# Cross-attention block: the LayerNorm's centering on ScalarE, one combined product on DVE, and a V projection and three slices of Wo in the first iteration

## What was changed

ScalarE now computes mean - y in place (scale -1, bias mean) at steps 21 and 23. GpSimd negates gamma once, and DVE multiplies by rstd and the negated gamma in one instruction, at steps 26 and 29 of an iteration; beta is added by GpSimd one step later, or by DVE in the last iteration. V projection 2 of the first batch and the slices 1 to 3 of Wo leave the prologue and become tasks of iteration 0, at steps 1, 9, 18 and 20. The second half of Wo is loaded into the buffer of y, and the load of the next context half is issued ahead of the stack copies of unit 0.

```diff
+    FIRST = {1: ("V", 2), 9: ("W", "o", 1), 18: ("W", "o", 2), 20: ("W", "o", 3)}
-    LN_STEP = 3 * UNIT
+    GAMMA_STEPS = (3 * UNIT + 2, 3 * UNIT + 5)
-                ("W", "v", 2), ("W", "v", 3), ("K", 3, 0), ("W", "o", 0), ("V", 0), ("W", "o", 1), ("W", "o", 2), ("V", 1),
-                ("W", "o", 3), ("V", 2)]
+                ("W", "v", 1), ("Q", 1), ("W", "v", 2), ("W", "v", 3), ("K", 3, 0), ("W", "o", 0), ("V", 0), ("V", 1)]
...
-        found.update(OUTPUT if not known or b > 0 else {})
+        found.update(OUTPUT if not known or b > 0 else FIRST)
...
+        wo_in = (w_in[:, 3, 0:WO_HALF], y[:])
...
-            load_w("o", Wo)
+            load_wo_half(0)
+            sp.wait_ge(bias_turned, 1)
+            load_wo_half(1)
             sp.wait_ge(task_saved, prologue.index(("Q", 0)) + 1)
+            load_ctx(1, 0)
             fill_stack(0)
-            load_ctx(1, 0)
             load_x(1)
...
# ScalarE
+            def center(q, batch):
+
+                act.wait_ge(mean_ready, 2 * batch + q + 1)
+                nc.scalar.activation(y[0:QP, q], y[0:QP, q], ACT.Identity, bias=mean_var[0:QP, q, 0:1],
+                                     scale=-1.0).then_inc(centered, 1)
...
                         attn_high(u, g_u, after_o)
+                    if has_output(b) and s - 3 in O_STEPS:
+                        center(O_STEPS.index(s - 3), b - 1)
...
# DVE
-            def center(q, batch):
+            def times_gamma(q, batch):
+
+                dve.wait_ge(centered, 2 * batch + q + 1)
                 dve.wait_ge(rstd_ready, 2 * batch + q + 1)
-                nc.vector.tensor_scalar(y[0:QP, q], y[0:QP, q], mean_var[0:QP, q, 0:1], rstd[0:QP, q:q + 1],
-                                        ALU.subtract, ALU.mult).then_inc(centered, 1)
-
-            def gamma_beta(q, batch):
-
-                dve.wait_ge(centered, 2 * batch + q + 1)
-                nc.vector.tensor_tensor(y[0:QP, q], y[0:QP, q], rows["gamma"][0:QP], ALU.mult).then_inc(last_scaled, 1)
-                dve.wait_ge(last_scaled, 1)
+                nc.vector.scalar_tensor_tensor(y[0:QP, q], y[0:QP, q], rstd[0:QP, q:q + 1], rows["gamma"][0:QP],
+                                               ALU.mult, ALU.mult).then_inc(y_scaled, 1)
+
+            def last_beta(q, batch):
+                dve.wait_ge(y_scaled, 2 * batch + q + 1)
                 nc.vector.tensor_tensor(y[0:QP, q], y[0:QP, q], rows["beta"][0:QP], ALU.add).then_inc(last_ready, 1)
...
-                    last = isinstance(b, int) and b == B
-                    wait_for_rstd = 4 if last else 3
-                    if has_output(b) and s - wait_for_rstd in O_STEPS:
-                        center(O_STEPS.index(s - wait_for_rstd), b - 1)
-                        if last and s - wait_for_rstd == O_STEPS[1]:
-                            dve.wait_ge(rows_loaded, 3 * DMA)
-                            gamma_beta(1, b - 1)
+                    if has_output(b) and s in GAMMA_STEPS:
+                        dve.wait_ge(gamma_turned, 1)
+                        times_gamma(GAMMA_STEPS.index(s), b - 1)
+                        if isinstance(b, int) and b == B:
+                            last_beta(GAMMA_STEPS.index(s), b - 1)
...
# GpSimd
-            def times_gamma(q, batch):
-                pool.wait_ge(centered, 2 * batch + q + 1)
-                nc.gpsimd.tensor_tensor(y[0:QP, q], y[0:QP, q], rows["gamma"][0:QP], ALU.mult).then_inc(y_scaled, 1)
...
+            nc.gpsimd.tensor_scalar(rows["gamma"][0:QP], rows["gamma"][0:QP], -1.0, None, ALU.mult).then_inc(gamma_turned, 1)
...
-                        last = isinstance(b, int) and b == B
-                        for q in range(1 if last else 2):
-                            at = O_STEPS[1] + 3 if last else LN_STEP + 2 * q
-                            if s == at:
-                                times_gamma(q, b - 1)
-                            if s == at + 1:
+                        for q in range(2):
+                            if s == GAMMA_STEPS[q] + 1 and not (isinstance(b, int) and b == B):
                                 plus_beta(q, b - 1)
```

More of the change, by code:

```diff
@@ L48, in build @@
     AHEAD, INSIDE, BEHIND = range(3)
+    WO_HALF = DT // 2
     WARM_UP = 8
@@ L102, in build @@
     SPLIT_KINDS = ("ctxT", "xT", "K", "Q", "W")
-    prologue = [("W", "k", 0)] + [("ctxT", i) for i in range(3)] + [("xT", 0), ("xT", 1), ("W", "k", 1), ("W", "k", 2), ("K", 0, 0),
[4 rows of a table removed]
+    prologue = [("W", "k", 0), ("ctxT", 0), ("ctxT", 1), ("ctxT", 2), ("xT", 0), ("xT", 1), ("W", "k", 1), ("W", "k", 2),
[3 rows of a table added]
     PRO = len(prologue)
@@ L156, in tasks_before @@
             return PRO + sum(len(tasks_of(i)) for i in range(b))
-        return PRO - len(OUTPUT) + (len(OWN) + len(NEXT) + len(OUTPUT)) * b
+        return PRO + len(FIRST) - len(OUTPUT) + (len(OWN) + len(NEXT) + len(OUTPUT)) * b
     def splits_before(b):
-        return len([t for t in prologue if t[0] in SPLIT_KINDS]) + len([t for t in {**OWN, **NEXT}.values() if t[0] in SPLIT_KINDS]) * b
+        found = prologue + ([] if isinstance(b, int) and b == 0 else list(FIRST.values()))
+        return len([t for t in found if t[0] in SPLIT_KINDS]) + len([t for t in {**OWN, **NEXT}.values() if t[0] in SPLIT_KINDS]) * b
     def inputs_of(t):
@@ L261, in build @@
         token_high_saved, token_low_saved, split_seen = sem("token_high_saved"), sem("token_low_saved"), sem("split_seen")
-        w_loaded = {w: [sem(f"w{w}{f}_loaded") for f in range(DT if w == "k" else 1)] for w in "qkvo"}
+        w_loaded = {w: [sem(f"w{w}{f}_loaded") for f in range(DT if w == "k" else 1)] for w in "qkv"}
+        wo_loaded = [sem(f"wo{i}_loaded") for i in range(2)]
         bias_loaded, rows_loaded, bias_turned = sem("bias_loaded"), sem("rows_loaded"), sem("bias_turned")
@@ L276, in build @@
         recip_ready, attn_scaled, attn_low_saved = sem("recip_ready"), sem("attn_scaled"), sem("attn_low_saved")
-        last_sums_ready, last_scaled, last_ready = sem("last_sums_ready"), sem("last_scaled"), sem("last_ready")
+        last_sums_ready, last_ready = sem("last_sums_ready"), sem("last_ready")
         stats_ready, mean_ready, centered, bias_ready = sem("stats_ready"), sem("mean_ready"), sem("centered"), sem("bias_ready")
@@ L283, in build @@
         const_ready, resid_ready, var_eps_ready, rstd_ready = sem("const_ready"), sem("resid_ready"), sem("var_eps_ready"), sem("rstd_ready")
+        gamma_turned = sem("gamma_turned")
         y_scaled, y_ready = sem("y_scaled"), sem("y_ready")
@@ L442, in load_w, with load_wo_half @@
             def load_w(w, W):
-                sp.dma_start(w_in[:, "qkvo".index(w)], W.rearrange("(t p) d -> p t d", p=P)).then_inc(w_loaded[w][0], DMA)
+                sp.dma_start(w_in[:, "qkv".index(w)], W.rearrange("(t p) d -> p t d", p=P)).then_inc(w_loaded[w][0], DMA)
+            def load_wo_half(half):
+                rows_in = Wo[P * WO_HALF * half:P * WO_HALF * (half + 1)].rearrange("(t p) d -> p t d", p=P)
+                sp.dma_start(wo_in[half], rows_in).then_inc(wo_loaded[half], DMA)
             def load_wk_rows(f):
-                sp.dma_start(w_in[:, "qkvo".index("k"), f], Wk[P * f:P * f + P]).then_inc(w_loaded["k"][f], DMA)
+                sp.dma_start(w_in[:, "qkv".index("k"), f], Wk[P * f:P * f + P]).then_inc(w_loaded["k"][f], DMA)
             load_wk_rows(0)
@@ L475, in after @@
                     return before + max(tasks[STEP_OF[t]][1] for t in kinds) + 1
+                moved_readers = max((place + 1 for s, (t, place, _) in tasks.items() if isinstance(b, int) and b == 0 and s in FIRST and t[0] == "V"), default=0)
                 def wait_split(t):
@@ L482, in turn_when_free @@
                 def turn_when_free(t):
-                    sp.wait_ge(task_ready, after(LAST_READERS[t]) if t in LAST_READERS else before)
+                    sp.wait_ge(task_ready, after(LAST_READERS[t]) if t in LAST_READERS else before + moved_readers)
                     sp.sem_inc(split_seen, 1)
@@ L490, in store_half @@
                 def store_half(q):
-                    if q == 1 and isinstance(b, int) and b == B:
-                        sp.wait_ge(last_ready, 1)
+                    if isinstance(b, int) and b == B:
+                        sp.wait_ge(last_ready, q + 1)
                     else:
@@ L568, in task @@
                 elif kind == "W":
-                    if t[1] == "k" or t[2] == 0:
+                    if t[1] == "o":
+                        pe.wait_ge(wo_loaded[t[2] // WO_HALF], DMA)
+                    elif t[1] == "k" or t[2] == 0:
                         pe.wait_ge(w_loaded[t[1]][t[2]], DMA)
+                    for piece in inside:
+                        scores_keymajor(*piece)
+                    rows_in = wo_in[t[2] // WO_HALF][:, t[2] % WO_HALF] if t[1] == "o" else w_in[:, "qkv".index(t[1]), t[2]]
                     for k in range(DT):
```

(2 more changed lines are left out.)

## The program it belongs to

```python
q = (queries @ Wq.T + bq).reshape(B, Nq, HEADS, D_K).transpose(0, 2, 1, 3)
k = (keys @ Wk.T + bk).reshape(B, Nk, HEADS, D_K).transpose(0, 2, 1, 3)
v = (values @ Wv.T + bv).reshape(B, Nk, HEADS, D_K).transpose(0, 2, 1, 3)
att = jnp.einsum('bhqd,bhkd->bhqk', q, k) / np.sqrt(D_K).astype(np.float32)
att = jax.nn.softmax(att, axis=-1)
out = jnp.einsum('bhqk,bhkd->bhqd', att, v)
out = out.transpose(0, 2, 1, 3).reshape(B, Nq, HEADS * D_K)
out = out @ Wo.T + bo
out = queries + out
mean = jnp.mean(out, axis=-1, keepdims=True)
var = jnp.var(out, axis=-1, keepdims=True)
out = (out - mean) / jnp.sqrt(var + 1e-05) * gamma + beta
```

## Where the time went without the edit

| | |
|---|---|
| time before, median of 3 runs | 668.23 us (667.76 to 674.51) |
| profiled execution: its time, its span | 669.29 us, 667.5 us |
| mean granted TensorE clock | 0.978 of full speed |
| PE busy | 628.5 us, 94% |
| DVE busy | 475.5 us, 71% |
| ACT busy | 342.8 us, 51% |
| POOL busy | 479.2 us, 72% |
| chain that ended last | PE 75%, DVE 12%, POOL 8%, issue 4%, ACT 0% |

### Profiler output for the unedited kernel

The page is one execution under the profiler, slowest core; times in us unless marked ns, Lnnn a source line. Parts: engine busy times, 40 slices in busy tenths (PEclk is TensorE's granted clock), DMA queues, the critical chain, the costliest instruction groups (busy, mean ns, idle before and its releaser), DMA issues.

```text
span 667.5 us, 14800 instructions
## 1 busy us (share of the span) xinstructions
PE 628.5 (94%) x5217; PEld 427.1 (64%) x5217; DVE 475.5 (71%) x680; ACT 342.8 (51%) x657; POOL 479.2 (72%) x458
## 2 busy tenths in 40 slices
PE   9989999998999988999899999999899998998893
PEld 7756676666666655766666666666567665664452
DVE  4677778668687665776777776775867766666875
ACT  5524556544656444564565553654465644545470
POOL 9302686858988587685898769785896858787882
PEclk9999999999999988999999998999999998998998
DMA  8377634461365413553135532666036521321010
GB/s 304 107 200 147 145 80 83 124 138 39 92 160 125 104 26 94 135 139 86 28 96 154 142 60 77 135 113 149 11 96 153 96 55 31 96 77 36 1 57 27
DMA packets 96016, 67.04 MB, mean 100 GB/s; under 512 B 69892, under 2 KB 82192, under 8 KB 95952
## 3 DMA queue, kind: packets, MB, share of 16 engines
q1 hardware_dynamic: 95952, 66.16, 40.4%
HBM read 24.52 MB, written 3.67 MB: 42 GB/s over the span
## 4 chain that ended last, share of the span: by engine, by line
PE 75%; DVE 12%; POOL 8%; issue 4%; ACT 0%; POOLq 0%; DVEq 0%
PE ps_task L593 33%; PE ps_task L644 11%; PE ps_scores L604 10%; PE ps_scoresT L628 9%; DVE top L903 4%; PE ps_task L552 4%; POOL pair_sums L1013 3%; PE ps_scores L593 2%; PE ps_task L670 2%; POOL head_sums L1018 2%; DVE y L871 1%; DVE attn_sums L910 1%; DVE y L887 1%; DVE stats L874 1%; POOL head_sums L1021 1%
## 5 line engine op out<-in xcount | busy, mean ns | idle before, releaser
L791 ACT ACTIVATE probsT<-ps_scoresT 125x448 f32<-125x448 f32 x384 | 204.2, 545 | 226.0 <-PE ps_scoresT L628 223.5
L903 DVE TENSOR_REDUCE top<-ps_scores 112x1 f32<-112x750 f32 x256 | 235.8, 928 | 109.9 <-PE ps_scores L604 108.3
L1013 POOL TENSOR_TENSOR pair_sums<-probsT 125x672 f32<-125x672 f32 x122 | 203.2, 1666 | 137.4 <-ACT probsT L791 127.7
L628 PE MATMUL ps_scoresT<-stacks 100*125 100x224 f16 x768 | 135.9, 262 | 0.8 <-ACT probsT L791 0.4
L593 PE MATMUL ps_task<-wvT,ctxT 128*125 128x512 f16 x564 | 135.2, 379 | 0.9 <-DVE parts L859 0.9
L604 PE MATMUL ps_scores<-stacks 96*112 96x512 f16 (+1 forms) x512 | 127.0, 330 | 7.4 <-DVE top L903 4.7
L593 PE MATMUL ps_task<-ctxT,wkT 128*128 128x375 f16 x708 | 132.4, 326 | 0.1
L628 PEld LDWEIGHTS ps_scoresT<-stacks 100*125 100x125 f16 x768 | 94.8, 138 | 40.0 <-ACT probsT L791 4.9
L644 PE MATMUL ps_task<-probsT,v 125*32 125x224 f32 x1488 | 86.9, 379 | 15.0 <-DVE parts L859 14.6
L1018 POOL TENSOR_TENSOR head_sums<-pair_sums 125x224 f32<-125x224 f32 x122 | 93.0, 763 | 10.4
L593 PEld LDWEIGHTS ps_task<-wvT,ctxT 128*125 128x125 f16 x564 | 73.1, 136 | 33.4 <-DVE parts L859 1.1
(11 more groups left out here) (100 smaller groups left out, 526.4 us busy)
## 6 DMA issues: line engine op xcount, KB each, us to landing
stacks<-parts SPq DMA_DIRECT2D x256, 60.9 KB, 2.0
ctx_in<-in_ctx SPq DMA_DIRECT2D x8, 768.0 KB, 5.5
stacks<-parts SPq DMA_DIRECT2D x128, 46.9 KB, 2.0
resid<-in_x SPq DMA_DIRECT2D x8, 448.0 KB, 3.7
ctx_in<-in_ctx SPq DMA_DIRECT2D x7, 512.0 KB
out_y<-y SPq DMA_DIRECT2D x16, 224.0 KB, 2.5
x_in<-in_x SPq DMA_DIRECT2D x8, 256.0 KB, 3.2
stacks<-parts SPq DMA_DIRECT2D x128, 14.0 KB, 1.8
```

Source lines behind the costliest of these rows:

```text
L628: last = nc.tensor.matmul(ps_scoresT[0:KP, piece % 2, NQ * i:NQ * i + NQ], stacks[:, g, h, KP * k:KP * k + KP], stacks[:, g, h, Qc], start ...
L791: nc.scalar.activation(probsT[0:KP, g % 2, h, 2 * j:2 * j + 2, :].rearrange("p k q -> p (k q)"), ps_scoresT[0:KP, piece % 2, 0:2 * NQ], AC ...
L903: nc.vector.tensor_reduce(top[0:QP, g % 2, HG * q + h:HG * q + h + 1], ps_scores[0:QP, s % RING, 0:NK], AX.X, ALU.max).then_inc(top_ready, 1)
L1013: nc.gpsimd.tensor_tensor(pair_sums[0:KP], probsT[0:KP, g % 2, h, 0:3, :], probsT[0:KP, g % 2, h, 3:6, :], ALU.add).then_inc(pair_sums_rea ...
```

## Expected

The prediction took TensorE to bound the middle iterations, except where it waits for a late engine. Its sum: 668.2 - 13 - 2 - 2 - 1.5 + 3.5 = 653.2 us, predicted as 653 us, range 646 to 660.

## Measured

Change in run time: -3.2%.

The changed kernel takes 648.16 us (median of 4 runs, 645.6 to 649.45), the kernel before 668.0 us (667.73 to 674.51). The ratio is 0.9676, with a 95% interval of 0.9609 to 0.9743.

The account below looks back on a forecast made before the run.

Parts of the forecast that it names:

- The cause that it named: On DVE, centering of the output's second half (1.83 us) runs just ahead of the row maximum and the awaited subtraction.
- The wait: Attention matmuls waiting for DVE's subtraction: about 2.2 of the 2.4 us to go, six times, 13 us.
- ScalarE's price: Two 512-column activations, about 0.6 us each, in a nearly full stretch: 0.5 us TensorE delay per iteration, 3.5 us in all.
- The seventh iteration: Seventh iteration, which has such a centering ahead of a maximum too: about 2 us gained.
- The end: At the end, centering beside the rstd on another engine and one product for two steps: about 2 us saved.
- The start: V projection (2.60 us) and three short transposes leave the start; projection perhaps half hidden, transposes only move: 1.5 us gained.
- The strongest way to a slower kernel: Activations delay exponentials by 1.2 us in seven iterations, subtraction wait stays: about 676 us; slower by over 1%: chance 0.02.

Follow-up runs that it names:

- the LayerNorm part alone: The kernel before with only centering on ScalarE at steps 21 and 23 and one product on DVE at 26 and 29; prologue unchanged: 647.42 us, ratio 0.9677.

## Looking back

### Why the prediction was right in its outcome, and which terms were off

The prediction was 653 us (646 to 660), faster; the kernel takes 648.16 us, 20 us less than before. The cause that it named holds, and most of its terms have other sizes. In the spans of the two traces, 667.5 and 647.2 us, the gain is 20.3 us where the prediction's terms add up to 15.

**The main cause.** The measured gain comes from the order of work on DVE at steps 21 to 24 of an iteration. There the attention matmuls wait for DVE's subtraction of a K projection. Before the change two centerings ran ahead of it, of 0.88 and 1.83 us in iterations 1 to 4 and of 0.88 and 0.87 us in iterations 5 and 6, and the matmuls waited 2.4 us in each, 14.6 us in all; after it the same wait is 1.7 us in all. Two runs settle it. With the same centering on DVE, only five or six steps later, and nothing given to ScalarE, the kernel took 647.78 us (ratio 0.9682). With the changed kernel's centering put back on DVE at its old steps, and everything else of the change kept, it took 669.58 us (ratio 0.9996), and its trace shows the same six waits, 14.6 us. So neither fewer operations on DVE or GpSimd, nor the engine that centers, nor the joined product is needed for the gain; what is needed is that the centerings don't stand ahead of that subtraction.

**The wait: right in cause, too small in size.** The prediction let 2.2 of the 2.4 us go, six times, 13 us. Of the wait itself 12.9 us went, nearly as predicted, but not by 2.2 us each time: four waits of 2.4 us go whole and two keep 0.83 us. The prediction took what makes DVE late in iteration 1 for all six. In iterations 5 and 6 DVE's attention low part, ahead of the centering, takes 1.46 us in place of 0.43 and stays. The six stretches from output to output that hold such a wait became 19.8 us shorter together (2.78, 5.59, 2.79, 3.62, 3.28 and 1.74): 13.3 us of idle TensorE and 6.5 us in which it was busy. What the prediction left out is these 6.5 us, the state in which a stall leaves TensorE. The 48 attention matmuls behind the wait took 2.48 us in two iterations and 3.9 to 4.16 us in four, where the granted clock was at its lower level, 1.2 of 2.4 GHz; after the change they take 2.48 us everywhere. Between equal stretches this shows as 78.19 and 78.20 us against 77.35 us, so only 0.84 us for each such fall: the matmuls take 1.65 us more, but a later wait of 0.88 us for GpSimd's head sums, which the stretches without a fall have, is gone. In the stretch that lost 5.59 us the clock also stayed up behind a pause of 2.26 us, where before it had fallen behind one of 2.78 us (0.85 granted from 258 to 264 us). That part isn't shown to come from the change: with the LayerNorm part alone the clock fell behind a pause of 2.15 us at the same place (0.72 granted from 254 to 260 us), and the stretch took 78.59 us in place of 77.02. The mean granted clock rose from 0.978 to 0.988. The Trainium skill, page "TensorE: Matmul & The Clock Gate", section "What's actually happening", says that the gate knows two levels, 1.2 and 2.4 GHz, and that the lower one is where an idle TensorE falls; the rows agree with it (0.50 granted from 403 to 405 us, behind a wait of 2.43 us).

**ScalarE's price: mis-sized, none is seen.** The prediction took 0.5 us for each iteration, 3.5 us in all, for two activations of about 0.6 us. They take 0.71 us each. But from the first eviction of an output to the scores of step 25 (151.78 to 161.88 us before, 153.65 to 163.74 us after) TensorE needed 10.10 us before and 10.09 us after. The first stretch with such a wait took 74.57 us with ScalarE centering and 74.64 with DVE centering late. ScalarE was nearly full for a few microseconds, but in the kernel before it had short waits for TensorE in between (0.42 us ahead of the K projection's high part), and behind this place it stood idle (for 3.09 us in the changed kernel, until 167.47 us). The Trainium skill, page "ScalarE: Activation LUTs", section "What ACT_TABLE_LOAD costs", gives 280 ns and 0.833 ns per column for an activation with a bias from memory; for 512 columns that is an estimate of 0.71 us, and the trace agrees with its 0.71 us.

**The seventh iteration: over-estimated.** The prediction took 2 us, for a centering of 1.81 us ahead of a row maximum that TensorE waited 2.18 us for. That wait is gone, but TensorE waits for other row maxima instead (0.51, 0.84 and 1.31 us), and the stretch from the seventh output to the eighth became only 0.80 us shorter (39.39 to 38.59 us; 39.24 with the LayerNorm part alone). DVE has a full path of its own there: in the changed kernel the chain of work that ended last runs through DVE without a break from 608 to 626 us, with two head sums of the last unit in it:

```profile
619.17 0.85 DVE top L928
620.02 4.90 DVE head_sums L945 x2
624.92 1.48 DVE attn_sums L935 x2
```

The stretch ahead of it (from the sixth output to the seventh) gained 1.74 us only. In the trace after the granted clock was 0.66 from 590 to 600 us; before it fell as well, but later (0.72 from 608 to 614 us), so that less of that fall lay in this stretch. With the LayerNorm part alone, where the mean clock was 0.992, it took 66.96 us against 70.03 in the trace after and 71.77 before.

**The end: right in cause, a little smaller.** Predicted were 2 us, for a centering beside the rstd and one product for two steps; from the last statistics' start to the last beta's end it took 5.92 us before (658.89 to 664.81) and 4.35 us after (640.16 to 644.51), 1.57 us less. DVE finished the first half, product and beta, while GpSimd made the second half's rstd, and then waited 0.55 us for it: rstd, and no longer DVE, sets the end. With the centering late on DVE, whose last iteration is as before, the end took as long as before (10.81 us from the last output's eviction, 10.86 before, 9.29 in the changed kernel).

**The start: the step that failed.** The prediction gained 1.5 us from a V projection and three Wo slices that leave the prologue. In the trace of the changed kernel the first output came 1.87 us later instead. TensorE did come out ahead: the row maxima of the first unit were turned at 52.10 us instead of 54.36. But the prediction followed TensorE and DVE alone. The load of the next context half is issued by SyncE behind 16 stack copies of about 0.6 us each and two transposes, at 50.85 us against 50.57 before, although TensorE was 2.3 us ahead; ScalarE's exponentials stand behind the rounding of that half in program order, and TensorE then waited 1.25 us for them, and the clock fell behind that wait (0.57 granted from 61 to 65 us). The kernel before with the moved projection and slices alone took 667.71 us, a ratio of 0.9973 (0.9939 to 1.0007): no gain is shown, and one of 1.5 us isn't excluded. Issuing that one load at 44.48 us let the changed kernel's first output statistics start at 151.01 us instead of 154.37, and 1.49 us earlier than in the kernel before (152.50), which is the size that was predicted; two traces with the late load and no drop of the clock had 151.96 and 152.32. Whether this shortens the whole kernel was not resolved: 645.45 against 648.16 us, with overlapping intervals of their ratios.

**How the sum came out.** The miss of 5.3 us is smaller than its parts. The six stretches, net of ScalarE's work, gave 19.8 us for a forecast of 13 less 3, which is 9.8 us more; the start gave 3.4 us less than forecast, the seventh iteration 0.7 less (0.80 for a forecast of 2 less 0.5) and the end 0.4 less. That 653 us lay so near to 648.16 is in part luck.

**The strongest way to a slower kernel** was that the subtraction would stay late because ScalarE's high part would be. It did not happen: that high part started at 162.36 us and the subtraction at 163.47, behind a row maximum, in time for the matmuls.

### What to carry to other kernels

When the bounding engine waits once per iteration on a helper that is only 71% busy, look at what stands ahead of the awaited operation in the helper's program order, and first try to move that a few steps later on the same engine; here this alone gave the full 3%. Look there in each iteration and not in one: in two of six another operation was the long one, and it kept 0.83 us of the wait. Count a stall on TensorE as more than its length: look at the durations and the granted clock of the matmuls right behind it. And work taken out of a prologue gains only until the next queue that doesn't get shorter, here SyncE's issues; follow that queue before adding the gain to the sum.

### What the runs showed of the hardware

The time of an operation on DVE goes with what GpSimd does beside it. The centering took 0.515 us at the least and 1.83 us at the most, in the kernel before, for the same 112x512 values. The long ones end right behind a GpSimd sum: before, the centering ran from 161.56 to 163.39 us and GpSimd's sum of 672 columns from 160.81 to 163.10; with it put back on DVE, 161.02 to 162.84 and 160.27 to 162.56. Both times it ended 0.28 or 0.29 us after the sum. With the centering late on DVE it took 0.54 us at 165.73, where only a short sum of GpSimd (165.25 to 165.92) stood ahead. The attention low part shows the same in iteration 5 of the kernel before: 1.46 us from 476.60 to 478.06, where the sum ran from 476.20 to 477.81, and 0.43 us in iteration 1, where the sum beside both was the long one, 2.29 us against 1.61. The Trainium skill, page "SBUF — State Buffer", section "SBUF: two separate sides", says that some operations of DVE share a pair of ports with GpSimd under an exclusive lock, and that the loser blocks until the holder is done. The rows fit that; no run here took the GpSimd sum away to show it. In four of the six iterations the centering took 1.83 us in place of 0.52, so 1.3 us more at the very place where DVE was awaited.

The clock's fall behind a stall isn't certain. The same wait of 2.42 to 2.44 us was followed by slow matmuls in four iterations and not in two, and the wait for the exponentials near 58 us by a fall in one of the three traces that have it. The kernel before shows it in its times as well: among its runs beside the experiments, one with a granted clock of 0.983 took 666.94 us, and one with 0.970 took 674.23.
